# Layer 1's attention: where the first-pass tiles, the inversion of the sums and VectorE's low parts stand among the units

**Profiler page.** One profiled execution on the slowest core, in us unless ns is written; L12 is line 12 of the kernel. 1 busy time (PEld: TensorE's weight loads), 2 busy tenths in 40 slices (PEclk: granted clock), 3 DMA queues, 4 the chain that ended last, 5 costly groups with the idle time before them and its releaser, 6 DMA issues. The chain is left out here.

```text
span 4165.2 us, 49752 instructions
## 1 busy us (share of the span) xinstructions
PE 3061.0 (73%) x17034; PEld 1729.9 (42%) x17034; DVE 1937.1 (47%) x4280; ACT 1389.1 (33%) x2709; POOL 851.4 (20%) x700
## 2 busy tenths in 40 slices
PE   5789984878998558888873768585574888458576
PEld 2323333555554223333361345363342233336465
DVE  3466634335888355555522458143321767323312
ACT  3234431333444115555511300112222355225421
POOL 0101110212443236666620200001001000101100
PEclk9989997997999779999985879797697899679898
DMA  3221104110001331222122221312212210330142
GB/s 118 69 48 33 34 14 133 35 53 12 19 19 44 118 94 30 39 39 38 14 67 78 48 76 34 147 52 91 88 59 93 32 33 12 102 116 26 66 154 94
DMA packets 212462, 257.32 MB, mean 62 GB/s; under 512 B 51753, under 2 KB 164755, under 8 KB 210739
## 3 DMA queue, kind: packets, MB, share of 16 engines
q1 hardware_dynamic: 194419, 210.85, 17.3%
q0 software_dynamic: 17856, 44.03, 4.8%
HBM read 163.74 MB, written 88.85 MB: 61 GB/s over the span
## 5 line engine op out<-in xcount | busy, mean ns | idle before, releaser
L870 POOL TENSOR_TENSOR l1a_p_lo<-l1a_probs,l1a_p_hi 128x1024 f16<-128x1024 f32 x144 | 267.1, 1856 | 211.9 <-ACT l1a_probs L1068 211.8
L2982 DVE SCALAR_TENSOR_TENSOR f_acc<-ps,f_gates,f_acc 128x256 f32<-128x256 f32 x672 | 277.9, 476 | 14.7 <-PE ps L2915 14.7
L1091 DVE TENSOR_REDUCE l1a_nmax<-ps 128x1 f32<-128x512 f32 (+3 forms) x384 | 200.1, 551 | 150.8 <-PE ps L925 120.9
L1091 DVE TENSOR_REDUCE l0a_nmax<-ps 128x1 f32<-128x512 f32 (+3 forms) x384 | 200.9, 555 | 121.8 <-PE ps L925 92.8
L2902 PE MATMUL ps<-f_x_parts,f_wf 128*128 128x512 f16 x1056 | 251.3, 382 | 7.5 <-DVE f_x_parts L2956 7.5
L1091 DVE TENSOR_REDUCE l3a_nmax<-ps 128x1 f32<-128x512 f32 (+3 forms) x384 | 199.2, 553 | 80.6 <-PE ps L925 65.9
L1075 ACT ACTIVATE l0a_probs<-ps 128x1024 f32<-128x1024 f32 (+1 forms) x192 | 145.6, 811 | 229.4 <-PE ps L953 181.9
L1067 ACT ACTIVATE l1a_p_hi<-ps 128x1024 f16<-128x1024 f32 x192 | 158.0, 823 | 163.1 <-PE ps L953 137.3
L1075 ACT ACTIVATE l3a_probs<-ps 128x1024 f32<-128x1024 f32 (+1 forms) x192 | 148.6, 809 | 185.7 <-PE ps L953 149.4
L922 PE MATMUL ps<-l1a_ks,l1a_qs 128*128 128x512 f16 (+3 forms) x384 | 124.6, 345 | 95.0 <-DVE l1a_nmax L1091 73.3
L2882 POOL TENSOR_TENSOR f_h_parts<-f_hid,f_h_parts 128x512 f16<-128x512 f32 x132 | 152.0, 1157 | 198.6 <-ACT f_h_parts L2935 198.6
(11 more groups left out here) (681 smaller groups left out, 6502.1 us busy)
## 6 DMA issues: line engine op xcount, KB each, us to landing
f_w<-in_L_ffn_w_dram SPq DMA_DIRECT2D x16, 1024.0 KB, 7.1
l1a_qs<-l_q_h SPq DMA_DIRECT2D x64, 128.0 KB
f_wf<-in_L_ffn_W_dram SPq DMA_DIRECT2D x99, 64.0 KB, 2.0
l0a_qs<-l_q_h SPq DMA_DIRECT2D x32, 128.0 KB
l0a_ks<-l_k_h SPq DMA_DIRECT2D x16, 256.0 KB
f_xt<-xt SPq DMA_DIRECT2D x2, 2048.0 KB
l_q_h<-l1p_his SPq DMA_DIRECT2D x64, 64.0 KB, 1.6
l_q_l<-l1p_los SPq DMA_DIRECT2D x64, 64.0 KB, 1.7
```

The lines of the kernel that those rows point to most:

```text
L870: pool.tensor_tensor(ph_lo[:, n % SLOTS, :, 0:w], probs[:, n % FULL, :, 0:w], ph_hi[:, n % SLOTS, :, 0:w], ALU.subtract).then_inc(s_["low_ ...
L1091: dve.tensor_reduce(nmax[:, s % LEAD, f.chunk, f.p, f.tile:f.tile + f.n], src, AX.X, ALU.max, negate=True).then_inc(s_["maxed"], 1)
L2982: ins = dve.scalar_tensor_tensor(out=acc[:, t, :], in0=Y[i % 2][:, j, :], scalar=gates[:, t, ds(e + s, 1)], in1=acc[:, t, :], op0=ALU.mult ...
```

**Timings so far.**

| | before |
|---|---|
| time, median of 3 runs (lowest to highest) | 4167.22 us (4154.2 to 4177.11) |
| profiled execution, its time and its span | 4167.1 us, 4165.2 us |
| TensorE, VectorE, ScalarE, GpSimd busy, whole span | 3061.0, 1937.1, 1389.1, 851.4 us |
| this attention's stretch (1566 to 2100 us) | 534.00 us |
| TensorE, VectorE, ScalarE, GpSimd busy in it | 436.41, 284.90, 314.76, 337.77 us |
| granted clock in it | 0.98 |

**Task.**

```python
x = _layernorm(x + _L1_attn_ref(x, L1_attn_Wq, L1_attn_Wk, L1_attn_Wv, L1_attn_Wo), axis=-1)

def _L1_attn_ref(x, Wq, Wk, Wv, Wo):
    q = (x @ Wq).reshape(B, T, 16, 64).transpose(0, 2, 1, 3)
    k = (x @ Wk).reshape(B, T, 4, 64).transpose(0, 2, 1, 3)
    v = (x @ Wv).reshape(B, T, 4, 64).transpose(0, 2, 1, 3)
    k = jnp.repeat(k, 4, axis=1)
    v = jnp.repeat(v, 4, axis=1)
    q = _apply_rope(q, cos, sin)
    k = _apply_rope(k, cos, sin)
    att = jnp.einsum('bhtd,bhsd->bhts', q, k) / math.sqrt(64)
    att = jnp.where(mask, att, -jnp.inf)      # mask: lower triangle
    att = jax.nn.softmax(att, axis=-1)
    y = jnp.einsum('bhts,bhsd->bhtd', att, v)
    return y.transpose(0, 2, 1, 3).reshape(B, T, 1024) @ Wo
```

**Patch.** In this attention alone (`split`), the items of a step are dealt evenly over six places in each pair of units (two in the even unit, after its scores; four in the odd unit: one after the scores, two after the values, one after the sums) in place of by modelled cost. The inversion of a step's sums on VectorE stands one unit later, and so does the DMA that returns the inverted sums. VectorE's low part of a unit stands behind the items of the next unit.

```diff
-    def lay(self, PR, C, ones):
+    def lay(self, PR, C, ones, split=False):
...
+            if split:
+                spots = [(n, k) for n in range(self.first_unit[s], self.first_unit[s + 1]) for k in ((0, 1, 1, 2) if n % 2 else (0, 0))]
+                for i, it in enumerate(todo):
+                    n, k = spots[i * len(spots) // len(todo)]
+                    beside[n][k].append(add(it))
+                continue
...
-    items, before, beside, rest = plan.lay(PR, C, not own_sums)
+    items, before, beside, rest = plan.lay(PR, C, not own_sums, split)
...
-    invert_after = [[s for s in range(S) if s + INV < S and plan.first_unit[s + INV + 1] - 1 == n] for n in range(U)]
+    invert_after = [[s for s in range(S) if s + INV < S and plan.first_unit[s + INV + 1] - 1 + (1 if split else 0) == n] for n in range(U)]
...
-                        if at == 1 and s >= 2:
+                        if at == 2 and s >= 2:
                             pool.wait_ge(s_["recips"], s - 1)
                             pool.dma_start(r_row[0:G, (s - 2) % KEEP, :], r_col[:, (s - 2) % KEEP, :]).then_inc(r_ld[(s - 2) % KEEP], 16)
...
-                    if split and by_dve(n):
-                        w = QC - units[n][1].off
-                        dve.wait_ge(s_["exps"], n + 1)
-                        dve.tensor_tensor(ph_lo[:, n % SLOTS, :, 0:w], probs[:, n % FULL, :, 0:w], ph_hi[:, n % SLOTS, :, 0:w], ALU.subtract).then_inc(s_["low_dve"], 1)
+                    for m in ([n - 1] if n < U - 1 else [n - 1, n]) if split else ():
+                        if m >= 0 and by_dve(m):
+                            w = QC - units[m][1].off
+                            dve.wait_ge(s_["exps"], m + 1)
+                            dve.tensor_tensor(ph_lo[:, m % SLOTS, :, 0:w], probs[:, m % FULL, :, 0:w], ph_hi[:, m % SLOTS, :, 0:w], ALU.subtract).then_inc(s_["low_dve"], 1)
                     for s in invert_after[n]:
                         invert(s)
-                for s in range(max(S - INV, 0), S):
+                for s in range(max(S - INV - (1 if split else 0), 0), S):
                     invert(s)
```

**After the run.** The kernel now needs 0.66% more time.

The kernel became slower: 4193.07 us (median of 5 runs, 4185.47 to 4196.45) against 4161.39 us (5 runs, 4154.2 to 4177.11) for the kernel before, a ratio of 1.0066 with a 95% interval from 1.004 to 1.0091. The prediction was 4122 us.

A forecast was written before the change was run, and what follows sets the result against it. TensorE was taken as the fullest engine in the 534 us attention, left idle mostly by VectorE. Gains of 34 and 19 us less 8 us lost made 45 us, so 4167 - 45 = 4122 us, range 4090 to 4154 us.

The forecast's parts named there:

- 34 us from the inversion: VectorE's inversion of a step's sums, one unit later, no longer waits for their DMA: 15 x 2.28 = 34 us gained.
- 19 us from the even deal: First-pass matmuls' other 44 waits for row maxima, 37 us: dealing items evenly takes about half, 19 us gained.
- items in bunches: Cause given for the first-pass matmuls' other 44 waits for maxima, 37 us: items standing in bunches.
- 8 us lost to later low parts: VectorE's wide low part, 2.55 us, 16 times, now close ahead of the values needing it: 0.5 us each lost.
- Later low parts hold up the values, 4186 us: In 48 units VectorE's later low parts delay values and ScalarE 1.5 us, costing 72 us; slower by over 0.5%: chance 0.04.

**Why the prediction was wrong.**

**What made the kernel slower.** The even deal of TensorE's small tasks (score tiles of a first pass, whose row maxima VectorE takes, and one transpose of these maxima a step) laid the last maximum of a step, the merge of its two rows of maxima and the transpose directly behind each other, and moved the merge into a low part (the difference of two exponentials, subtracted by GpSimd or VectorE) that GpSimd was working on. The merge grew from 0.17 to 1.66 us or more in each of the 15 steps concerned, TensorE stood still for 2.57 to 2.79 us at each, and worked at the lower clock behind 12 of these stalls. With the merge alone rewritten to read one input in place of two, at the same place, it took 0.17 us again and the kernel 4146.1 us against 4193.1 us for the changed kernel and 4163.8 us for the kernel before. Inside the attention, 22.3 us of the difference to the changed kernel was TensorE's idle time and 17.6 us its own work, for the same instructions, as the granted clock went from 0.96 to 0.99. The even deal alone, in the kernel before, took 4183.5 us.

The Trainium skill ("SBUF — State Buffer", the section "Who interferes with whom") says that a VectorE instruction with two SBUF inputs contends with a GpSimd instruction that reads SBUF, that the port pair which the two engines share is an exclusive lock, and that the order of issue decides which of them blocks; one with at most one SBUF input, outside the two-port modes, does not contend. The traces agree: the merge with two inputs ended 0.02 us after GpSimd's low part, the one with a single input took 0.17 us inside such a low part.

**Where the bound lay.** The prediction said that TensorE is the fullest engine there and VectorE what it mostly waits for. The first held in every trace. The second held in the changed kernel (64.6 us for VectorE against 41.9 us for the exponentials); with the merge freed the two are level (43.5 and 43.9 us).

**"34 us from the inversion."** VectorE's wait for the DMA that brings the sums to be inverted did go, as said, when the inversion came a unit later. TensorE's wait behind it did not, and this term was mis-sized three times. The stalls of TensorE behind the inversion were 14 and made 29.4 us, not 15 of 2.28 us. With the items dealt as before, and only the inversion, the return of the sums and the low parts moved, the kernel took 4145.9 us, a gain of 18 us, but 23.0 us of those stalls were still there: the join of the sums, 5.3 us in all before, now lay in GpSimd's low parts and took 32.0 us. And with the even deal alone VectorE already waited only 12.4 us for the DMA, against 56.0 us before: I added two savings of which one had taken most of the other.

**"19 us from the even deal."** This is the step that failed. The prediction took half of the first-pass matmuls' other waits for maxima as the gain of an even deal, and put the deal's effect on everything else at nothing. The wait for maxima did fall, with all changes together from 71.5 to 4.0 us. But the sum counted only that line. The transpose is an item of the same chain, one that needs the last maximum and the merge and not the one two before, and its wait rose from 4.1 to 50.6 us; the wait for exponentials rose from 21.8 to 41.9 us. `lay` itself shows it before any run: by its formula the last maximum and the transpose get the two places behind the values of one and the same unit, where before a unit's scores stood between them. The deal alone cost 20 us (4183.5 us against 4163.8 us).

The reason given for these other waits, items in bunches, was half of it. The even deal alone did bring the whole wait for maxima from 72.1 to 18.6 us. But 33.6 us of it had been 14 stalls of 2.4 us behind VectorE's wide low part, itself held up by a low part of GpSimd, and with the items dealt as before those 14 went when the low part was moved.

**"8 us lost to later low parts."** The sign was wrong: with the low parts back at their own unit the changed kernel took 4191.6 us, the same within the runs' uncertainty, and with the merge freed the later low parts gained 10 us (4146.1 against 4156.6 us). The values did wait for them, 10.0 us in the changed kernel, but the first-pass matmuls waited less by more than that (4.6 us in place of 28.1 us with the merge freed). The wide low part's mean was 2.55 us before and 1.61 us in the changed kernel, and it was 1.21 us where it began ahead of GpSimd's low part: the 2.55 us held time spent waiting for GpSimd and was no price of its own.

**"Later low parts hold up the values, 4186 us"**, the slower end that I named. That time is near the measured one by luck, as the mechanism was another: the values waited 10.0 us in 16 places, not 72 us.

**What stays open.** The changed kernel took 4193.1 us and the even deal alone 4183.5 us; their intervals overlap (1.004 to 1.0091, and 1.0027 to 1.0058), so whether the shifts cost anything on top of the deal isn't settled. How the gain of 18 us with the items dealt as before divides between the inversion and the low parts was read from the trace and not run. The even deal doubled TensorE's wait for exponentials (43.9 us over the whole attention against 21.8 us); with the transpose alone moved into the next unit, behind its scores, that wait was 21.1 us again, while other waits grew and the kernel took 4167.2 us. So it hangs on where the transpose stands; the way it comes about wasn't tried.

**What to carry to other kernels.**

When items are dealt anew along an engine's order, go through those that need the item right in front of them (a transpose of the last maxima, a merge) and keep other work between; evening out the rest can move the whole wait onto them. In these traces a tiny two-input VectorE operation on SBUF ended with the GpSimd operation that it met, so its price depended on when it came and not on its size: compare the shortest, median and longest time of such operations between two profiles, and write them with one input where they stand on the chain. Two savings in the same loop are to be taken one behind the other and not added. Before a group of waits is given a cause, look at what stood in front of the longest of them: here two kinds of stall, each 14 times, made 63.0 us of 72.1 us.

**What the runs showed of the hardware.**

A minimum over 128x8 elements took 0.17 us when GpSimd was idle and 1.66 us (up to 1.88 us) when it was issued into a GpSimd subtraction of 128x1024; an addition of the same size took up to 2.09 us in the same way, and a wide subtraction of VectorE (128x1024) 2.75 us, against 1.21 us where it began ahead of GpSimd's. The profile books all of it as busy time of VectorE, not as a wait: the changed kernel's VectorE is 10.9 us busier in the attention than before, though nothing was added for it to do: the merges are 22.6 us longer, the wide low parts 15.1 us shorter.

A stall of 2.57 us was followed by 3.6 us of unbroken work of TensorE at about half its clock (granted 0.53), and in the kernel before a stall of 2.40 us was followed by 3.0 us at 0.50, the lower of the two levels (1.2 GHz; the full one is 2.4 GHz). Another stall there, of 2.28 us, was followed by matmuls of 0.39 us, the same length as before it, and of the changed kernel's 15 stalls of 2.57 us or more three were followed by work at 1.00: the length of the stall alone did not decide it. The Trainium skill ("TensorE: Matmul & The Clock Gate", the section "What's actually happening") describes these two levels; the granted clocks of 1.00 and 0.50 agree. Between the changed kernel and the one with the merge freed, 17.6 us of the attention's 39.9 us went with the clock, close to the 22.3 us of idle time.
